# Last four QK passes among the first attention units, FFN sign centred sooner, W1's low halves on GpSimd

**Profile.** How to read it: one execution, slowest core, us unless ns; L and a number is a source line. 1 busy time by engine, 2 the same in 40 slices (tenths; PEclk the granted TensorE clock), 3 DMA queues, 4 the chain that set the end, 5 groups by cost and what they waited for, 6 DMA issues and landing times.

```text
span 351.0 us, 7008 instructions; the slowest of 8 cores (348.6 to 351.0 us)
## 1 busy us (share of the span) xinstructions
PE 319.9 (91%) x2928; PEld 178.5 (51%) x2928; DVE 251.2 (72%) x385; ACT 219.5 (63%) x269; POOL 208.1 (59%) x109
## 2 busy tenths in 40 slices
PE   0189999999799999999999999899899999999992
PEld 0134444444246666666666667654465545455551
DVE  1698667758956666666767659705789976998886
ACT  1190577755669999999999999803665431412273
POOL 2169954992279999999999998600142220203155
PEclk9999999999969999999999999999999999999998
DMA  7999590200003030303040100000000000000014
GB/s 171 294 352 317 117 208 4 63 0 0 2 0 76 18 82 13 92 2 92 2 93 2 32 33 2 2 2 0 2 0 2 0 2 2 0 2 0 2 60 179
DMA packets 8303, 20.34 MB, mean 58 GB/s; under 512 B 1616, under 2 KB 2000, under 8 KB 7632
## 3 DMA queue, kind: packets, MB, share of 16 engines
q1 hardware_dynamic: 8272, 19.90, 20.7%
HBM read 11.49 MB, written 2.10 MB: 39 GB/s over the span
## 4 chain that ended last, share of the span: by engine, by line
PE 68%; DVE 12%; issue 8%; POOL 6%; DMA 2%; ACT 2%; SPq 0%; POOLq 0%; DVEq 0%; ACTq 0%
PE PS L327 9%; PE PS L329 9%; PE PS L328 9%; PE PS L417 7%; PE PS L491 5%; PE PS L490 5%; POOL RP L1040 4%; PE PS L512 3%; PE PS L510 3%; PE PS L514 3%; PE PS L367 3%; DMA xn<-in_xT 2%; PE PS L378 2%; POOL x_lo L1040 1%; DVE R L1445 1%
## 5 line engine op out<-in xcount | busy, mean ns | idle before, releaser
L1164 DVE TENSOR_REDUCE mx<-PS 128x1 f32<-128x1024 f32 x64 | 78.3, 1224 | 39.2 <-PE PS L417 39.2
L1040 POOL TENSOR_TENSOR RP<-RP 128x1024 f16<-128x1024 f32 x29 | 61.5, 2135 | 17.4 <-ACT RP L881 17.4
L490 PE MATMUL PS<-R 128*128 128x512 f16 x128 | 49.5, 387 | 1.9 <-DVE R L1150 1.9
L491 PE MATMUL PS<-R 65*128 65x512 f16 x128 | 49.7, 388 | 0.0
L881 ACT ACTIVATE RP<-PS 128x1024 f16<-128x1024 f32 x48 | 49.0, 1020 | 0.0
L877 ACT ACTIVATE RP<-PS 128x1024 f32<-128x1024 f32 x43 | 44.1, 1026 | 7.3 <-PE PS L491 4.2
L510 PE MATMUL PS<-V,RP 128*128 128x65 f16 x384 | 40.3, 193 | 1.2 <-POOL RP L1040 1.2
L512 PE MATMUL PS<-V,RP 128*128 128x64 f16 x384 | 40.3, 195 | 0.0
L417 PE MATMUL PS<-R 128*128 128x512 f16 x128 | 39.5, 390 | 0.9 <-DVE mx L1164 0.9
L514 PE MATMUL PS<-V,RP 128*128 128x65 f16 x384 | 40.2, 192 | 0.0
L510 PEld LDWEIGHTS PS<-V,RP 128*128 128x128 f16 x384 | 35.7, 96 | 7.4 <-POOL RP L1040 2.0
(11 more groups left out here) (226 smaller groups left out, 829.5 us busy)
## 6 DMA issues: line engine op xcount, KB each, us to landing
R<-R SPq DMA_DIRECT2D x48, 128.0 KB, 2.4
R<-in_w SPq DMA_DIRECT2D x1, 2048.0 KB, 20.8
out<-R SPq DMA_DIRECT2D x8, 256.0 KB, 2.1
xn<-in_xT SPq DMA_DIRECT2D x3, 512.0 KB, 8.2
RP<-in_w_pairs SPq DMA_DIRECT2D x3, 512.0 KB, 12.7
RP<-in_w_v SPq DMA_DIRECT2D x1, 1024.0 KB, 12.3
R<-in_w_ffn SPq DMA_DIRECT2D x1, 1024.0 KB, 16.4
R<-in_w_out SPq DMA_DIRECT2D x1, 1024.0 KB, 18.8
```

What stands on the lines that cost most here:

```text
L490: pe.matmul(dst, K1r[:, s1, kt], Q1r[:, s1, half(hf)], start=True, stop=False)
L491: ins = pe.matmul(dst, K2r[0:D + 1, s2, kt], Q2r[0:D + 1, s2, half(hf)], start=False, stop=True)
L1040: nc.gpsimd.tensor_tensor(Pl[g % 4], P32[g % 3], Ph[g % 4], ALU.subtract).then_inc(plo, 1)
L1164: vec.tensor_reduce(mx[:, h % 2, tt:tt + 1], PS[:, 6:8, :], AX.XY, ALU.max).then_inc(mx_red, 1)
```

**Starting point.**

- median of 3 runs: 352.92 us (352.71 to 353.16)
- the profiled execution: 352.86 us; span of its slowest core 351.0 us
- busy: TensorE, VectorE, ScalarE, GpSimd: 319.9 (91%), 251.2 (72%), 219.5 (63%), 208.1 (59%) us
- mean granted TensorE clock, slowest core: 0.986
- chain that ended last: TensorE 68%, VectorE 12%, issue 8%, GpSimd 6%

**Computes.**

```python
# layer 0, per image: x is (1024 tokens, 512 channels)
x = group_norm(x, 32 groups)
q, k, v = split(x @ w_qkv.T + b_qkv)                 # 8 heads of 64
att = softmax(q @ k.T / sqrt(64)); y = att @ v
x = x + group_norm(y @ w_out.T + b_out, 32 groups)
# layer 1
h = rmsnorm(layernorm(x), g)
t = x + linear_attention(h @ wq.T, h @ wk.T, h @ wv.T) @ wo.T   # w_1 = wq|wk|wv
w = sign(weight - mean(weight)) * mean(abs(weight))   # weight is 512 x 512
y = layernorm(t) @ w + bias
out = t + round(clip(y, -1, 1) * 7) / 7
```

**Change tried.** Passes 12 to 15 go to banks 4 and 5, which the accumulators use later, and are computed between the first score groups: SC(0), pass 12, MX(11), SC(1), pass 13, MX(12), pass 14, MX(13), pass 15, and the loop goes on with SC(2). The FFN sign's column means are multiplied after pass 8 instead of 11, and VectorE subtracts them after pass 9. GpSimd and no longer VectorE subtracts W1's low halves: two before the first Pl, two before the third. ScalarE's and VectorE's queues follow that order.

```diff
--- before.py
+++ after.py
@@ -212,6 +212,10 @@
             else:
                 eng.wait_ge(plo, g + 1 - sum(u < g for u in LO_DVE))
 
+        def qk_bank(p):
+
+            return p if p < 8 else p % 4 if p < 12 else 4 + p % 2
+
         def tr_bank(h):
 
             return 0 if h == 0 else 5
@@ -342,7 +346,7 @@
             group_var(7, gm, 0, CT, g1_var_in, 1, g1_var)
 
             def qk_dst(p):
-                return 2 * (p // 4) + (p // 2) % 2, PS[:, p if p < 8 else p % 4, :]
+                return 2 * (p // 4) + (p // 2) % 2, PS[:, qk_bank(p), :]
 
             def QK(p):
 
@@ -350,7 +354,13 @@
                 if p % 4 == 0:
                     pe.wait_ge(wp_hi, p // 4 + 1)
                     pe.wait_ge(wpr_lo, p // 4)
-                pe.wait_ge(qk_lo, p - 3 if p >= 12 else p - 7)
+                if p < 12:
+                    pe.wait_ge(qk_lo, p - 7)
+                elif p < 14:
+                    pe.wait_ge(v_lo, 8)
+                    pe.wait_ge(ws_ok, CT)
+                else:
+                    pe.wait_ge(qk_lo, p - 1)
                 for c in range(CT):
                     ins = mm3(dst, wqh[:, w, c, :], wql[:, w, c, :], xh[:, c, half(p % 2)], xl[:, c, half(p % 2)], c == 0, c == CT - 1)
                 ins.then_inc(qk_mm, 1)
@@ -422,7 +432,9 @@
                 pe.wait_ge(mx_red, 8 * h + 8)
                 if h == 0:
                     pe.wait_ge(c_in, 16 * 4)
-                elif h > 1:
+                elif h == 1:
+                    pe.wait_ge(qk_lo, 4 * PAIRS)
+                else:
                     pe.wait_ge(y_ok, 2 * h - 2)
                 pe.transpose(PS[0:TT, tr_bank(h), 0:P], mx[:, h % 2, :], ident[:]).then_inc(mt_ps, 1)
 
@@ -451,25 +463,24 @@
 
             pe.wait_ge(f7_in, 2)
             pe.wait_ge(m_row, 1)
-            for p in range(8, 4 * PAIRS):
+            for p in range(8, 12):
                 QK(p)
+                if p == 8:
+
+                    pe.wait_ge(memsets, 4)
+                    pe.wait_ge(sign_ok, 1)
+                    pe.wait_ge(v_lo, 7)
+                    for c in range(CT):
+                        ins = pe.matmul(PS[:, 4, :], cmean[:], wsg[:, c, :], start=c == 0, stop=c == CT - 1)
+                    ins.then_inc(cs_mm, 1)
                 if p == 10:
 
-                    pe.wait_ge(memsets, 4)
                     pe.wait_ge(s_lo, 1)
                     pe.wait_ge(mx_red, MX_AHEAD)
                     for i in range(2):
                         for s in (wsum_h, wsum_l):
                             ins = pe.matmul(PS[:, 6 + i, :], cmean[:], s[:, half(i)], start=s is wsum_h, stop=s is wsum_l)
                     ins.then_inc(cw_mm, 1)
-                if p == 11:
-
-                    pe.wait_ge(memsets, 4)
-                    pe.wait_ge(sign_ok, 1)
-                    pe.wait_ge(v_lo, 8)
-                    for c in range(CT):
-                        ins = pe.matmul(PS[:, 4, :], cmean[:], wsg[:, c, :], start=c == 0, stop=c == CT - 1)
-                    ins.then_inc(cs_mm, 1)
 
             def SC(g):
 
@@ -481,7 +492,7 @@
                 if g == 0:
                     pe.wait_ge(k2_ms, 1)
                 if g < 2:
-                    pe.wait_ge(qk_lo, 4 * PAIRS - 2 + 2 * g)
+                    pe.wait_ge(qk_lo, 10 + 2 * g)
                 if g >= 2:
                     pe.wait_ge(phi, g - 1)
                 for c in range(2):
@@ -498,7 +509,7 @@
                     wait_lo(pe, g)
                     if g == 0:
                         pe.wait_ge(v_lo, 8)
-                        pe.wait_ge(ws_ok, CT)
+                        pe.wait_ge(qk_lo, 4 * PAIRS - 1)
                     if kp == 0 and g >= 8:
                         pe.wait_ge(y_ok, g // 4 - 1)
                     if g % 8 == 4 and g // 8 < H - 1:
@@ -529,14 +540,23 @@
                     ins = pe.transpose(PS[:, bank, q * P:(q + 1) * P], y_tok[:, hf * 4 + q, c * P:(c + 1) * P], ident[:])
                 ins.then_inc(yt_mm, 1)
 
-            for g in range(UNITS + 1):
+            SC(0)
+            QK(12)
+            MX(MX_AHEAD)
+            SC(1)
+            QK(13)
+            MX(MX_AHEAD + 1)
+            QK(14)
+            MX(MX_AHEAD + 2)
+            QK(15)
+            for g in range(2, UNITS + 1):
                 x = g + MX_AHEAD
                 if g < UNITS:
                     SC(g)
 
                 if x % 8 == 0 and x // 8 <= H:
                     TR(x // 8 - 1)
-                if x < UNITS:
+                if g >= 3 and x < UNITS:
                     MX(x)
                 if g >= 3:
                     AV(g - 3, 0)
@@ -790,7 +810,7 @@
                     act.wait_ge(sign_ok, 1)
                 elif p == 12:
                     act.wait_ge(wpr_lo, PAIRS + 1)
-                affine(qk(j, 2 * isk)[:, half(hf)], PS[:, p if p < 8 else p % 4, :],
+                affine(qk(j, 2 * isk)[:, half(hf)], PS[:, qk_bank(p), :],
                        bias=cols16[:, isk * CT + j:isk * CT + j + 1]).then_inc(qk_hi, 1)
 
             w_pair_hi(0)
@@ -853,22 +873,13 @@
                     act.wait_ge(xl_d, 2)
                     x_off(0)
 
-            for p in range(8, 4 * PAIRS):
-                qk_evac(p)
-                if p == 8:
-                    act.wait_ge(s_sum, 3)
-                    affine(wsum_h, wsum).then_inc(s_hi, 1)
-                elif p in (9, 10):
-                    x_off(p - 8)
-                elif p < 15:
-                    c = p - 11
-                    act.wait_ge(wc_ok, c + 1)
-                    affine(w1h[:, c, :], w_1in[:, c, :]).then_inc(w1_hi, 1)
-
-            for g in range(UNITS):
+            def w1_high(c):
+                act.wait_ge(wc_ok, c + 1)
+                affine(w1h[:, c, :], w_1in[:, c, :]).then_inc(w1_hi, 1)
+
+            def EXPS(g):
                 act.wait_ge(s_mm, g + 1)
                 if g == 0:
-                    act.wait_ge(wpr_lo, PAIRS + 3)
                     act.wait_ge(wv_lo, 2)
                     act.wait_ge(s_lo, 1)
                     act.wait_ge(cw_mm, 1)
@@ -876,10 +887,33 @@
                     wait_lo(act, g - 3)
                 nc.scalar.activation(P32[g % 3], pair_bank(g % 2), ACT.Exp, bias=LNPS,
                                      scale=0.125 / (WS * WS)).then_inc(p32, 1)
+                if g == 0:
+                    act.wait_ge(wpr_lo, PAIRS + 3)
                 if g >= 4:
                     act.wait_ge(av_mm, g - 3)
                 nc.scalar.activation(Ph[g % 4], pair_bank(g % 2), ACT.Exp, bias=LNPS,
                                      scale=0.125 / (WS * WS)).then_inc(phi, 1)
+
+            qk_evac(8)
+            act.wait_ge(s_sum, 3)
+            affine(wsum_h, wsum).then_inc(s_hi, 1)
+            qk_evac(9)
+            x_off(1)
+            qk_evac(10)
+            x_off(2)
+            qk_evac(11)
+            w1_high(0)
+            w1_high(1)
+            EXPS(0)
+            qk_evac(12)
+            EXPS(1)
+            qk_evac(13)
+            w1_high(2)
+            w1_high(3)
+            qk_evac(14)
+            qk_evac(15)
+            for g in range(2, UNITS):
+                EXPS(g)
             x_off(CT - 1)
             act.wait_ge(yt_mm, 8)
             affine(yTh[:, CT - 1, half(1)], PS[:, 6, :], bias=cols16[:, 8 + CT - 1:8 + CT]).then_inc(yt_hi, 1)
@@ -1029,11 +1063,20 @@
                     w_lo(dst[:, 2 * i:2 * i + 2, :].rearrange("p c o -> p (c o)"), src[:, i * T:(i + 1) * T],
                          hi[:, 2 * i:2 * i + 2, :].rearrange("p c o -> p (c o)"), wr_hi, 2 * n + i + 1, PAIRS - 1 + 2 * n + i)
 
+            def w1_low(c):
+                pool.wait_ge(w1_hi, c + 1)
+                nc.gpsimd.tensor_tensor(w1l[:, c, :], w_1in[:, c, :], w1h[:, c, :], ALU.subtract).then_inc(w1_lo, 1)
+
+            w1_low(0)
+            w1_low(1)
             for g in range(UNITS):
                 if g in LO_DVE:
                     continue
                 if g == 0:
                     pool.wait_ge(cw_mm, 1)
+                if g == 2:
+                    w1_low(2)
+                    w1_low(3)
                 pool.wait_ge(phi, g + 1)
                 if g >= 4:
                     pool.wait_ge(av_mm, g - 3)
@@ -1147,7 +1190,7 @@
             def qk_split(p):
                 j, isk, hf = p // 4, (p // 2) % 2, p % 2
                 dve.wait_ge(qk_hi, p + 1)
-                vec.scalar_tensor_tensor(out=qk(j, 2 * isk + 1)[:, half(hf)], in0=PS[:, p if p < 8 else p % 4, :],
+                vec.scalar_tensor_tensor(out=qk(j, 2 * isk + 1)[:, half(hf)], in0=PS[:, qk_bank(p), :],
                                          scalar=cols16[:, isk * CT + j:isk * CT + j + 1], in1=qk(j, 2 * isk)[:, half(hf)],
                                          op0=ALU.add, op1=ALU.subtract).then_inc(qk_lo, 1)
 
@@ -1183,23 +1226,33 @@
                                   vv[:, :, 0:D], ALU.subtract).then_inc(v_lo, 1)
 
 
-            for p in range(8, 4 * PAIRS):
-                qk_split(p)
-                if p == 8:
```

(41 more changed lines are left out.)

**Predicted.** It took the hand-over from the QK passes to the attention loop as the bound: residual 4 starts 4.7 us sooner, less 0.2 for small waits, so 4.5 us gained and 348.4 us forecast, range 346.8 to 350.6.

**After the run.** The kernel now needs 1.0% less time.

| | before | after |
|---|---|---|
| time, median | 352.95 us (352.71 to 353.40, 5 runs) | 349.48 us (348.70 to 349.77, 4 runs) |
| ratio of the means | | 0.9896 (0.9880 to 0.9912) |
| span of the slowest core, profiled execution | 351.0 us | 347.5 us |
| mean granted clock, lowest and highest of the eight cores | 0.985 to 0.992 | 0.995 to 0.997 |

The kernel became 1.04% faster (0.88 to 1.20%), some 3.5 us.

What follows compares the result with a forecast made beforehand.

Steps and rivals of the forecast that it cites:

- the end moves with residual 4: Attention loop, paced by GpSimd's residuals of 2.1 us each: the kernel's end moves by as much as residual 4 does.
- the clock: Stretch 98 to 102 us, at 0.50 before: with AV's operands ready, no gap should drop the clock.
- W1's low halves cost GpSimd nothing: Ahead of residual 2 on GpSimd: four low halves take about 8.5 us, in time in which it is idle before.
- the two score groups: TensorE ahead of scores 2: two score groups of 0.88 us each now stand there beside the same passes.
- VectorE's relief: VectorE ahead of the scores: it loses its crowd of work there; no time was given.
- The sum: TensorE ahead of scores 2: 90.59 + 1.76 (score groups) + 1.3 (three max pairs) = 93.7, against 96.54 before.
- the wait between the passes: TensorE between passes: small waits for centred weights, 0.2 us taken off the gain for all.
- The 4.7 us: Start of residual 4 on GpSimd: at 101.0 instead of 105.68, so 4.7 us sooner.
- The rival: Passes 12 to 15: waits open gaps (2.6 us), half clock costs 3.2, time 354.2 us; chance of slower 0.05.

**Why the time came out inside the range, and what was wrong behind it.**

The forecast was 348.4 us (346.8 to 350.6); 349.5 was measured. Of the gain, 4.5 us were forecast and 3.5 came. The sign, the place and the rough size were right, the reason only in part. In what follows a residual is the low half that GpSimd subtracts for one attention unit, counted from 0, and the stage is the time from ScalarE's evacuation of QK pass 8 to the start of residual 4, on one core.

**Main cause, as shown.** The kernel before lost its time because VectorE had W1's low halves and the pieces of the FFN's sign queued ahead of the low half of QK pass 15, for which the second unit's scores waited: 1.93 us of idle TensorE, and the half clock behind it. With the relief of VectorE's queue alone, all passes in their old places, the kernel took 350.2 us against 352.7 before and 349.5 with the whole change. The stage took 31.15 us, against 34.16 before and 30.58 after, both as means of the cores: 3.01 of 3.58 us, 84%. Either half of this relief was enough: with only W1's low halves moved to GpSimd the stage was 31.23 us, with only the sign centred sooner 31.15. In all these kernels residual 0 starts 22.8 us into the stage, as before, and what is gained is the pauses of GpSimd between residuals 0 and 4. The remaining 0.57 us come from the new order, which lets residuals 0 and 1 run sooner.

**Right: the end moves with residual 4.** The forecast read the loop as paced by GpSimd and moved the end with residual 4. That GpSimd and not TensorE, which is as full, sets this pace is not shown, but the end did move so. From there to the last residual it took 118.76 us before and 118.74 after, and the slowest core's span fell by 3.5 us, as did the start of that residual (105.68 to 102.19).

**Right: the clock.** It was expected to stay up once the gap was gone, and it was 1.00 after where it had been 0.50. With the old gap of 1.93 us and the 0.69 us behind it filled by 12 multiplications whose results nobody reads, and nothing else changed, the clock stayed at 1.00 and the stage fell from 34.16 to 32.90 us: half clock cost 1.26 us on the mean core. The Trainium skill, in "TensorE: Matmul & The Clock Gate", Part 1, "The HAM clock gate", has the same two states, 1.2 and 2.4 GHz, with starts of 512 columns 427 and 216 ns apart; the traces agree (0.43 us apart at 0.50, 0.22 at 1.00).

**Right: W1's low halves cost GpSimd nothing.** They took 8.4 us there (4.22 and 4.21), in time that it had free, and it still idled 2.63 us ahead of residual 2.

**Wrong: what the gain was put down to.** The forecast built it from the two score groups that now stand among the passes, and gave VectorE's relief half a sentence and no time. But the relief without the order gives 3.01 us of the stage; the order adds 31.15 - 30.58 = 0.57 us on top of it. How the gain would divide if the order came first is not measured, since either may close the same gap. The sum held in spite of this, since it added up TensorE's work ahead of scores 2 with the gap gone and the clock up, whatever closed the gap. The head start of two units is mostly not used: GpSimd works residuals 0 and 1 off by 91.2, has W1's halves until 95.4 and then waits for scores 2, which stand behind all four passes. With the old order it starts residual 0 at 93.89, just after pass 15, and runs without a pause, which brings it nearly as far.

**Wrong: the wait between the passes.** The forecast took off 0.2 us for all of them. One alone measured 0.61 us: the first max pair needs the banks in which W1's centring is read, and VectorE, which had worked without a pause since 75.78 us, ended its last piece of it only at 84.83. With that max pair behind the second unit's scores the stage was 29.97 us, 0.61 shorter, so that the order then adds 1.18 us to the relief. The times (348.7 to 348.9 us, against 348.7 to 349.8 after) are too close to show it. This is the mis-sized term.

**Wrong: one core taken for all.** The 4.7 us were worked out against the slowest core of the profile, whose stage was 34.74 us, the longest of the eight; the mean was 34.16, since the half clock lasted longer on some cores (clock 0.83 in the stretch 90 to 110 on that core, 0.91 on others). The whole change takes 4.16 us off that core's stage and 3.58 off the mean. Cores also enter the stage up to 2.4 us apart, and with equal stages, as after, the latest to enter ends the kernel: the slowest core after had entered 0.67 us later (71.61 against 70.94) than the slowest before. So the span fell by 4.16 - 0.67 = 3.5 us. The 4.7 us miss the 4.16 by 0.54: scores 2 came 0.6 us later in the stage than summed up, which is the wait of 0.61, and two later steps were some 0.06 shorter. The 0.67 us of entry is no part of the change, whose first edit comes behind it: on the cores of the kernel before, too, the entries lie 1.9 us apart.

**The rival.** Gaps among passes 12 to 15 with a fall of the clock, 354.2 us, did not come: one wait was there (0.61 us by starts, 0.45 in the timeline's bracket), and the clock stayed at 1.00.

**Left open.** Whether the new order alone, with VectorE's work as it was but placed well, would also remove the gap. With W1's low halves put back between the splits the stage was 32.48 us, but there one of VectorE's subtractions took 3.15 us beside GpSimd's residual and not the 1.21 us that it takes alone, which confounds the answer.

**What to carry to other kernels.**

Where an engine idles once at a hand-over, look first at the queue of the engine that it waits for: work there that nobody needs yet, in front of a small operation that somebody waits for, is cheaper to move than the passes themselves. When two parts of a change remove the same wait, each alone can get the gain, so take one away at a time before crediting either. Measure a stage between two events of the same core, over all cores, and not a start against the span: here that resolved 0.6 us where the times did not.

**What was not expected of the hardware.**

- A subtraction of 128x1024 on VectorE with both inputs in SBUF took 1.21 us with GpSimd idle. Beside GpSimd's subtractions one took 1.45 and the next 3.15 us, and that one ended 1.08 us behind GpSimd's, so that it did little until then; GpSimd's own, which had begun during the one of 1.45, took 2.35 us and not 2.13. VectorE's reduction from PSUM was 1.21 to 1.23 us at all times. The Trainium skill states in "SBUF — State Buffer", "Who interferes with whom", that a VectorE instruction with two SBUF inputs contends with a GpSimd instruction that reads SBUF; these rows agree.
- One gap of 1.93 us with 0.69 us behind it brought the clock to 0.50, on all eight cores. One of 1.72 us, with W1's halves back on VectorE in the kernel after, left it at 1.00 on all eight; what makes the difference is not shown. With the sign moved alone, gaps of 0.47, 0.45 and 0.45 us within 6 us left it at 1.00, and so did the 0.26, 0.68, 0.45 and 0.45 us with W1's halves moved alone.
- The half clock was of two lengths on the eight cores of one execution. In 90 to 110 us the clock was 0.83 on four, with stages of 34.37 to 34.74 us, and 0.91 on the others, with 33.42 to 33.95. With the clock up the stages of all cores agree within 0.02 us.
